# Four passes over a graph: own lists of gathered tiles for each pass, and preparations of the last pass moved into the max pass

**Profile.** How to read it: one execution, slowest core, us unless ns; L and a number is a source line. 1 busy time by engine, 2 the same in 40 slices (tenths; PEclk the granted TensorE clock), 3 DMA queues, 4 the chain that set the end, 5 groups by cost and what they waited for, 6 DMA issues and landing times.

```text
span 4078.9 us, 59682 instructions
## 1 busy us (share of the span) xinstructions
PE 3201.1 (78%) x22100; PEld 2252.7 (55%) x22100; DVE 1701.0 (42%) x3978; ACT 953.9 (23%) x2526; POOL 2316.9 (57%) x2287
## 2 busy tenths in 40 slices
PE   3688888888898989886667777767777775888877
PEld 2344444555567777774555555556555563544444
DVE  6456654233321222112455555555555552333223
ACT  2455554222220111101122222222222220000000
POOL 3665552656616666662655555556555544777775
PEclk6899999899999999998778767777777776988898
DMA  5444444656656666664333333333333337655553
GB/s 149 149 159 168 160 158 170 204 175 210 187 176 200 198 205 207 206 203 141 81 88 98 87 95 97 92 96 98 89 100 99 101 90 254 211 182 196 181 196 124
DMA packets 281637, 620.37 MB, mean 152 GB/s; under 512 B 58811, under 2 KB 192964, under 8 KB 273798
## 3 DMA queue, kind: packets, MB, share of 16 engines
q1 hardware_dynamic: 177222, 376.81, 27.2%
q0 software_dynamic: 102400, 238.30, 20.9%
q10 hardware_dynamic: 1728, 1.38, 0.1%
HBM read 472.17 MB, written 144.12 MB: 151 GB/s over the span
## 4 chain that ended last, share of the span: by engine, by line
PE 30%; issue 10%; another core or an unknown queue 5%; DVE 3%; ACT 2%; POOL 2%; DMA 1%; DVEq 1%; ACTq 0%; SPq 0%; POOLq 0%
PE banks L1716 9%; PE banks L1189 6%; PE banks L440 6%; PE banks L1208 3%; PE banks L1184 2%; POOL ring_of_rows L1783 2%; PE banks L1735 1%; PE banks L528 1%; PE banks L1103 1%; ACT arena L1355 1%; DVE arena L467 1%; ACT arena L1136 1%; DMA ring_of_rows<-message_pieces,span_sources 0%; DVE ring_of_rows L1289 0%
## 5 line engine op out<-in xcount | busy, mean ns | idle before, releaser
L1716 PE MATMUL banks<-arena 128*128 128x384 bf16 (+1 forms) x9457 | 1565.5, 314 | 140.0 <-issue 121.6
L1716 PEld LDWEIGHTS banks<-arena 128*128 128x128 bf16 x9457 | 921.1, 100 | 625.0 <-issue 233.1
L490 POOL DMA_INDIRECT arena<-tab_l,ring_of_rows x831 | 822.6, 990 | 660.2 <-PE banks L1189 371.7
L440 PE MATMUL banks<-arena 128*128 x1758 | 423.0, 348 | 381.3 <-issue 185.4
L1783 POOL DMA_INDIRECT ring_of_rows<-message_pieces,span_sources x432 | 464.9, 1076 | 251.8 <-issue 106.7
L1783 POOL DMA_INDIRECT arena<-h_pieces,span_sources x432 | 418.0, 968 | 310.6 <-issue 96.3
L440 PEld LDWEIGHTS banks<-arena 128*128 128x128 f32 x1758 | 328.1, 242 | 444.7 <-issue 443.2
L467 DVE TENSOR_TENSOR arena<-arena,banks 128x129 f32 x879 | 251.5, 286 | 565.7 <-PE banks L440 361.8
L1761 DVE TENSOR_TENSOR arena<-iota_bf,span_targets 128x768 bf16<-128x768 bf16 x234 | 129.9, 557 | 809.2 <-remote 343.4
L1783 POOL DMA_INDIRECT ring_of_rows<-x_pieces,span_sources x270 | 299.2, 1108 | 225.5 <-PE banks L1735 147.9
L1783 POOL DMA_INDIRECT ring_of_rows<-l_pieces,span_sources x270 | 265.2, 982 | 240.0 <-PE banks L1735 100.1
(11 more groups left out here) (246 smaller groups left out, 3078.7 us busy)
## 6 DMA issues: line engine op xcount, KB each, us to landing
arena<-edge_counts SPq DMA_DIRECT2D x84, 896.0 KB
arena<-edge_counts SPq DMA_DIRECT2D x84, 672.0 KB
edge_counts<-arena SPq DMA_DIRECT2D x34, 1568.0 KB
typed_counts<-arena SPq DMA_DIRECT2D x25, 1568.0 KB
arena<-scan_mask SPq DMA_DIRECT2D x208, 128.0 KB
arena<-typed_counts SPq DMA_DIRECT2D x25, 896.0 KB
arena<-typed_counts SPq DMA_DIRECT2D x25, 672.0 KB
arena<-tab_l,ring_of_rows POOLq DMA_INDIRECT x831
```

The costliest lines, as they stand in the source:

```text
L440: T.matmul(place(s, k.bank[:n_banks], cols), k.OH[:, s % OH_RING, :], k.RG[:, bass.ds(base, cols)], start=True, stop=True).then_inc(p.prod ...
L490: k.nc.gpsimd.indirect_dma_start(k.RG3[:, i % p.ring, at:at + width], None, table, bass.IndirectOffsetOnAxis(ap=k.SRC[:, i:i + 1], axis=0) ...
L1716: t = T.matmul(k.bank[i % N_SUMS][:, 0:rows.shape[-1]], counts[:, s, :], rows, start=s == 0 and n == 0, stop=s == NT - 1 and n == len(term ...
```

**Timings so far.**

| what | value |
|---|---|
| time, median of 3 runs | 4058.96 us (4049.77 to 4062.89) |
| the profiled execution's own time | 4082.83 us |
| its span in the trace | 4078.9 us |
| TensorE matmul busy | 3201.1 us (78%) |
| VectorE busy | 1701.0 us (42%) |
| ScalarE busy | 953.9 us (23%) |
| GpSimd busy | 2316.9 us (57%) |
| DMA moved | 620.37 MB, mean 152 GB/s |

**Task.**

```python
x = ln(x + L0(x))   # segment_sum(x[src], dst), two matmuls, inner layer norm
x = ln(x + L1(x))   # twice: segment_sum(l2norm(h)[src], dst), l2norm, matmuls (128 -> 256 -> 128)
x = ln(x + L2(x))   # segment_max(x[dst] @ Wd + x[src] @ Ws + weight * ww + bm, dst), two matmuls
x = ln(x + L3(x))   # segment_sum(where(type == 0, x[src] @ W_data.T + b_data,
                    #                   x[src] @ W_control.T + b_control), dst) + x @ W_self.T + b_self, relu
```

**Modification.** Each pass gets its own list of gathered tiles: `l0` and `l1a` 17 instead of 15, `l1b` 28 instead of 24, `l3` 22 instead of 24, so that `l3` has 27 matrix ("typed") tiles instead of 25. The count units of the typed tiles are spread over chunks 3 to 187 of the max pass, some chunks doing two. The slab pair of the first typed tile is loaded at chunks 150 and 156, the subtraction of its second type runs at chunks 176 and 180, and the first two one-hot batches of `l3` at 194 and 198. Source tiles 22 to 43 of `l3` are loaded at chunks 192 to 203, the others after the last step, in smaller loads with a semaphore per seven tiles; TensorE waits for each seven at the first typed tile. `l3` begins with seven stretches rather than 24 gathered steps. TensorE and VectorE no longer wait for the last stores of messages before `l3`. A scratch buffer has three parts instead of four.

```diff
-FEW = (1, 5, 8, 12, 15, 18, 21, 25, 28, 31, 34, 38, 41, 44, 46)
-MANY = tuple(sorted(FEW + (3, 9, 11, 17, 23, 27, 32, 42, 47)))
-GATHERED = {"l0": FEW, "l1a": FEW, "l1b": MANY, "l3": MANY}
+FEW = (1, 4, 7, 10, 13, 16, 18, 21, 24, 27, 30, 33, 36, 38, 41, 44, 46)
+MORE = tuple(sorted(FEW + (3, 12, 23, 32, 47)))
+MANY = tuple(sorted(MORE + (9, 15, 20, 26, 35, 40)))
+GATHERED = {"l0": FEW, "l1a": FEW, "l1b": MANY, "l3": MORE}
...
-TYPED_FROM = 3
+TYPED_FROM, TYPED_UNTIL = 3, 188
+FIRST_SLAB_AT = (150, 156)
+FIRST_TYPE_AT = (176, 180)
+FIRST_HOT_AT = (194, 198)
+SOURCES_AT = {192: ((22, 28),), 194: ((28, 35),), 196: ((35, 40),), 203: ((40, 42), (42, 44))}
+SOURCES_LAST = ((0, 7), (7, 14), (14, 21), (21, 22)), ((44, 47), (47, 48), (48, 49))
...
-LEAD, REST = {"l0": 4, "l1a": 2, "l1b": 2, "l3": 4}, 2
+LEAD, REST = {"l0": 4, "l1a": 2, "l1b": 2, "l3": 7}, 2
-FIRST_STEPS = {"l3": SPAN + BATCH}
...
-    if p.dense and p.layer in BEGUN and e in (k.nc.tensor, k.nc.vector):
+    if p.regular and p.layer in (*BEGUN, "l2") and e in (k.nc.tensor, k.nc.vector):
         return
...
+def typed_at(unit):
+    return TYPED_FROM + unit * (TYPED_UNTIL - TYPED_FROM) // (UNITS * len(TYPED))
+def typed_units(c):
+    return [divmod(unit, UNITS) for unit in range(UNITS * len(TYPED)) if typed_at(unit) == c]
...
+        for i, u in typed_units(c + 2) if p.regular else ():
+            if u % 2 == 0:
+                vector_typed_one_hots(k, 4 * i + u // 2)
+        if p.regular and c in FIRST_TYPE_AT:
+            vector_first_type(k, Plan(k, "l3", True), 0, FIRST_TYPE_AT.index(c))
+        if p.regular and c in FIRST_HOT_AT:
+            vector_rows_hot(k, Plan(k, "l3", True), FIRST_HOT_AT.index(c))
...
+        if p.regular and c in FIRST_SLAB_AT:
+            first_slab(FIRST_SLAB_AT.index(c))
+        for a, b in SOURCES_AT.get(c, ()) if p.regular else ():
+            for i in (len(TYPED) - 2, len(TYPED) - 1):
+                S.wait_ge(*typed_slab_stored(k, i))
+            load_messages(k, p, a, b)
...
-        early = [g for stage, g in p.due.values() if stage == "lo"]
-        for g in early:
-            load_messages(k, p, g)
+        for a, b in SOURCES_LAST[0]:
+            load_messages(k, p, a, b)
+        messages_stored(k, p, 43)
+        load_typed_slab(k, Plan(k, "l3", True), 1, 0)
+        for a, b in SOURCES_LAST[1]:
+            load_messages(k, p, a, b)
+        load_typed_slab(k, Plan(k, "l3", True), 1, 1)
...
-            if j == TYPED[0] and q == 0:
-                T.wait_ge(k.sem("park"), 16 * (PARKED + NG))
+            if j == TYPED[0]:
+                T.wait_ge(*messages_loaded(k, q))
```

More of the change, by code:

```diff
@@ L98 @@
 QUARTER = HALF_PAIRS // 2
-FEW = (1, 5, 8, 12, 15, 18, 21, 25, 28, 31, 34, 38, 41, 44, 46)
-MANY = tuple(sorted(FEW + (3, 9, 11, 17, 23, 27, 32, 42, 47)))
-GATHERED = {"l0": FEW, "l1a": FEW, "l1b": MANY, "l3": MANY}
+FEW = (1, 4, 7, 10, 13, 16, 18, 21, 24, 27, 30, 33, 36, 38, 41, 44, 46)
+MORE = tuple(sorted(FEW + (3, 12, 23, 32, 47)))
+MANY = tuple(sorted(MORE + (9, 15, 20, 26, 35, 40)))
+GATHERED = {"l0": FEW, "l1a": FEW, "l1b": MANY, "l3": MORE}
 COUNTED = tuple(j for j in range(NT) if j not in FEW)
-TYPED = tuple(j for j in range(NT) if j not in MANY)
+LEFT = tuple(j for j in range(NT) if j not in MANY)
+TYPED = tuple(j for j in range(NT) if j not in MORE)
 SPAN = 18
@@ L132 @@
 BATCH = 6
-LEAD, REST = {"l0": 4, "l1a": 2, "l1b": 2, "l3": 4}, 2
+JUNKS = 3
+LEAD, REST = {"l0": 4, "l1a": 2, "l1b": 2, "l3": 7}, 2
 TRAIL = {"l0": 14, "l1a": 14, "l1b": 7, "l3": 0}
-FIRST_STEPS = {"l3": SPAN + BATCH}
 BEGUN = {"l0": "l1a", "l1a": "l1b"}
@@ L260, in product_order @@
     steps = [(lead + each * (n * (SPAN + REST) + t + 1), ("rows", j, t)) for n, j in enumerate(GATHERED[layer]) for t in range(SPAN)]
-    order = [step for _, step in steps[:FIRST_STEPS.get(layer, 0)]]
-    del steps[:len(order)]
+    order = []
     for n, stretch in enumerate(stretches):
@@ L574, in scalar_squares @@
     for q, j in enumerate(gtiles(g)):
-        if q >= 4:
-            A.wait_ge(n.sem, at0 + q - 3)
-        t = A.activation(k.JUNK[:, q % 4, 0:width], src(j), ACT.Square, accum_out=k.SS[:, which, j:j + 1])
+        if q >= JUNKS:
+            A.wait_ge(n.sem, at0 + q - JUNKS + 1)
+        t = A.activation(k.JUNK[:, q % JUNKS, 0:width], src(j), ACT.Square, accum_out=k.SS[:, which, j:j + 1])
         if q + 1 < GROUPS[g]:
@@ L1079, in message_banks @@
     return (banks_of(g)[0], banks_of(g)[2]) if len(banks_of(g)) == 4 else banks_of(g)
-def typed_unit(c):
-    n = c - TYPED_FROM
-    return divmod(n, UNITS) if 0 <= n < UNITS * len(TYPED) else None
+def typed_at(unit):
+    return TYPED_FROM + unit * (TYPED_UNTIL - TYPED_FROM) // (UNITS * len(TYPED))
+def typed_units(c):
+    return [divmod(unit, UNITS) for unit in range(UNITS * len(TYPED)) if typed_at(unit) == c]
 def typed_slab_stored(k, i):
@@ L1110, in vector_typed_one_hots @@
     V = k.nc.vector
-    if quarter >= 4 * len(TYPED):
-        return
     i, part = divmod(quarter, 4)
@@ L1201, in tensor_l2 @@
         steps(k.slots[c][2])
-        if p.regular and typed_unit(c):
-            tensor_typed_counts(k, *typed_unit(c))
+        for i, u in typed_units(c)[:1] if p.regular else ():
+            tensor_typed_counts(k, i, u)
         T.wait_ge(k.sem("l2_scanned"), c + 1)
@@ L1209, in tensor_l2 @@
         t.then_inc(k.sem("l2_back"), 1)
+        for i, u in typed_units(c)[1:] if p.regular else ():
+            tensor_typed_counts(k, i, u)
         steps(k.slots[c][3])
@@ L1298, in vector_l2 @@
         message((c + 2) * CH + 3)
-        if p.regular and c + 2 >= TYPED_FROM and (c + 2 - TYPED_FROM) % 2 == 0:
-            vector_typed_one_hots(k, (c + 2 - TYPED_FROM) // 2)
+        for i, u in typed_units(c + 2) if p.regular else ():
[5 more added lines that the diff above has]
+            vector_rows_hot(k, Plan(k, "l3", True), FIRST_HOT_AT.index(c))
         steps(k.slots[c][3])
@@ L1355, in scalar_l2 @@
         A.copy(k.RG3[:, slot:slot + n, 0:H], wide(k.bank[BACK][:, 0:n * P], P)).then_inc(k.sem("l2_back_copied"), 1)
-        if p.regular and typed_unit(c):
-            scalar_typed_counts(k, *typed_unit(c))
+        for i, u in typed_units(c) if p.regular else ():
+            scalar_typed_counts(k, i, u)
         steps(k.slots[c][3])
@@ L1413, in store_typed, with first_slab @@
         S.dma_start(k.typed_dram[i], k.TSLAB[i % 2].rearrange("p s d -> p (s d)")).then_inc(typed_slab_stored(k, i)[0], 16)
+    def first_slab(h):
+        messages_stored(k, p, 23)
+        S.wait_ge(*typed_slab_stored(k, 0))
+        load_typed_slab(k, Plan(k, "l3", True), 0, h)
     load_mask(0)
@@ L1421, in sync_l2 @@
     for c in range(NCH):
-        if p.regular and typed_unit(c - 2) and typed_unit(c - 2)[1] == UNITS - 1:
-            store_typed(typed_unit(c - 2)[0])
-            load_keys(typed_unit(c - 2)[0] + 2)
+        for i, u in typed_units(c - 2) if p.regular else ():
+            if u == UNITS - 1:
+                store_typed(i)
+                load_keys(i + 2)
         if c + 2 < NCH:
@@ L1668, in slab_landed @@
     n = len(k.slabs[p.layer])
-    earlier = {"l1a": 0, "l1b": len(COUNTED[i % n::n]), "l3": len(COUNTED[i % n::n]) + len(TYPED[i % n::n])}[p.layer]
+    earlier = {"l1a": 0, "l1b": len(COUNTED[i % n::n]), "l3": len(COUNTED[i % n::n]) + len(LEFT[i % n::n])}[p.layer]
     return k.sem(f"slab_{i % n}_{h}"), 16 * (earlier + (2 if p.layer == "l3" else 1) * (i // n + 1))
@@ L2676, in dense_sync_l1b, with messages_stored, load_messages, messages_loaded @@
             load_nodes(g)
[L2682 to L2688, removed]
+def messages_stored(k, p, j):
+    for g in range(max(group_of(j) - 1, 0), group_of(j) + 1):
+        for what in ("l3", "l3b"):
+            k.nc.sync.wait_ge(*p.stored(what, g))
+def load_messages(k, p, a, b):
+    messages_stored(k, p, b - 1)
+    k.nc.sync.dma_start(k.YP[:, a:b, :], k.pieces["l3"].rearrange("(t p k) c -> p t (k c)", p=P, k=2)[:, a:b, :]).then_inc(
+        k.sem(f"load_messages_{a // POS}"), 16)
+def messages_loaded(k, q):
+    loads = sum(SOURCES_AT.values(), ()) + SOURCES_LAST[0] + SOURCES_LAST[1]
+    return k.sem(f"load_messages_{q}"), 16 * sum(a // POS == q for a, b in loads)
+def vector_first_type(k, p, i, h):
+    if i >= len(TYPED):
+        return
+    V, o, (a, b) = k.nc.vector, k.order, ((0, HALF), (HALF, NT))[h]
+    both, own = k.slabs["l3"][i % 2][:, a:b, :], k.slabs["l3"][i % 2][:, TYPED[i], :]
+    V.wait_ge(*slab_landed(k, p, i, h))
+    t = V.tensor_tensor(both, both, k.slabs1[i % 2][:, a:b, :], ALU.subtract)
+    if a <= TYPED[i] < b:
+        t.then_inc(o.sem, o.up())
+        V.wait_ge(o.sem, o.n)
+        t = V.tensor_tensor(own, own, k.IDB, ALU.subtract)
+    t.then_inc(k.sem("l3_slab"), 1)
 def load_typed_slab(k, p, i, h):
@@ L2735, in dense_vector_l3 @@
     V, o = k.nc.vector, k.order
[L2737 to L2749, removed]
     def sum_up(j):
@@ L2776, in node @@
             vector_invert(k, p, g, stage)
```

(8 more changed lines are left out.)

**Forecast.** The prediction took GpSimd's gathers and TensorE's matmuls to share the limit in the last pass, with GpSimd becoming the third pass's limit. Terms -15 - 6 - 25 + 12 - 60 = -94 us gave 3965 us, range 3910 to 4025.

**After the run.** Slower: a run takes 2.6% more time than it did.

The changed kernel took 4153.99 us (median of 9 executions, 4142.49 to 4195.69) against 4057.5 us before (10 executions, 4043.25 to 4078.5): ratio 1.0257, 95% interval 1.022 to 1.0293. It is slower. The profiled executions are nearer to each other than the medians: 4131.33 us (span 4127.3) against 4082.83 (span 4078.9).

The account below looks back on a forecast made before the run.

Parts of the forecast that it names:

- 46 us shorter that were forecast: First three passes: fewer matrix tiles and more gathered steps were to save 15, 6 and 25 us.
- the third pass, put at -25 us: `l1b`: four fewer matrix tiles save TensorE 35 us net; GpSimd becomes the limit, so 25 us of it is taken.
- The first two passes: `l0` and `l1a`: two matrix tiles each replaced by 36 gathered steps, -15 us (where counting goes too) and -6 us.
- The max pass: Max pass: 16 more count units, the first slab's subtraction and one-hots in its chain cost about +12 us.
- The way to end slower that was named: Max pass stretches 0.5 us in each of 208 chunks, 104 us: about 4080 us; slower overall given 0.07.
- The half sentence beside it: `l1b`, within the slower case: GpSimd keeps the third pass as long as it was.
- The last pass: `l3`: earlier first typed tile and 36 fewer gathers, allowing for part of the added matmuls, -60 us.
- The sum: Whole kernel: the terms for all five stretches add to -94 us, giving 3965 us; faster given 0.88.

**Why the prediction was wrong.**

**The main cause.** The change replaces matrix tiles of the first three passes by gathered steps, 36, 36 and 72 more, on the ground that TensorE is relieved. Those passes did not get the 46 us shorter that were forecast but grew by 13, 29 and 85 us in the traces, and putting their old lists back, with all else as changed, brought the kernel from 4153.99 to 4019.51 us, 0.9919 [0.9886, 0.9952] of the kernel before. Putting back only the third pass's list length (24 gathered tiles instead of 28) gave 4084.11 us. In the third pass the gathers themselves are the price: with 490 of its 504 left out, TensorE's work untouched, it took 608 us instead of 834; with their bytes brought by plain DMAs of SyncE into the same slots, 603 us.

**The step that failed: the third pass, put at -25 us.** The prediction set four matrix tiles less (65 us of TensorE) against 72 gathered steps of about 0.4 us each (29 us), and let GpSimd work at 1.2 to 1.27 us per gather, 600 to 640 us for 504. GpSimd keeps that only where a gather waits for nothing: the first 14 gathers of the pass start 1.25 us apart. Behind these, each waits for TensorE to free a slot, and the prediction put these waits at nothing. The spacing was 1.526 us with 432 gathers before and 1.498 with 504, and 1.545 with 432 again in the run with 24 tiles: it is a pace that the pass has, not slack that a shorter TensorE list uses up. Leaving out some 200 us of TensorE's matmuls in the third pass took it to 1.465 only, an eighth of the rows per gather to 1.510, two more slots to 1.472. So the length of the gathers' stretch is their number times about 1.5 us (1.465 to 1.545 in the seven traces in which the rows come by gathers): 72 more made the stretch of the gathers 95.6 us longer (753.4 against 657.8), whatever was taken off TensorE. The trace before already held the pace: 432 gathers in 658 us is 1.52 us each, well above the 1.25 that the prediction put under it, though the last pass was costed with 1.45 to 1.5.

**Why the pace is 1.5 and not 1.25 us, as far as it goes.** In the third pass TensorE issues, for some us at a time, only one or a few instructions every 0.70 us in runs of matmuls that wait for nothing; there were 79 such intervals before, 135 after, and 9 both without the gathers and with SyncE's DMAs in their place. Its clock falls to 1.2 GHz after such idle times (mean granted clock in the stretch of the gathers 0.98 before and 0.91 after; 1.00 from 1600 to 1700 us without the gathers). With the gathers, TensorE's signals that a step is done come late as well, and in bursts: 163 of 471 recorded ones within 0.06 us of the one before, though steps are at least 0.325 us apart, and some up to 7.8 us after the latest step. With the gathers left out, or with SyncE's DMAs in their place, each of the 504 signals came within 0.02 us of the end of its step. These signals are what GpSimd waits for before it reuses a slot. Its gathers paused 72 times for more than 0.7 us, mostly every 4 to 9 gathers, 136 us together, and 70 of the pauses ended within 0.3 us after such a signal, though the step that frees a slot began 5.1 us on average before the gather that reuses it. Without waits, 504 gathers 1.25 us apart would take 630 us and not 753. That the gathers on GpSimd cause the slow issue and the late signals is shown by taking them away; that the late signals make the pauses is read from the times in the traces; what in a gather holds TensorE up stays open. Their bytes do not (an eighth of them changed nothing).

**The first two passes: -15 and -6 us predicted, +13 and +29 measured.** Here the old lists alone brought back about 45 us of the trace. Their gathers, too, stood more than 1.25 us apart (1.76 and 1.52 us after), and 112 of their 118 pauses over 0.7 us ended within 0.3 us after a signal of TensorE, so the same account fits, but it was not tested there by removing gathers.

**The max pass: +12 us predicted, none seen.** It took 1398 us against 1416 with the 16 more count units, the first slab and the one-hots in it, and 1397 to 1427 in all eight traces with that work in it, so no cost can be told from its scatter. The way to end slower that was named, 0.5 us more in each of 208 chunks of this pass, did not happen. The half sentence beside it, that the third pass keeps its length, pointed to the right pass but not far enough: it grew by 85 us.

**The last pass: -60 us predicted, -61.6 measured.** TensorE entered it busy 51 of 65 us instead of 23 of 63, and 396 gathers 1.508 us apart replaced 432 at 1.533. In the traces this term held, because it went by the measured spacing and not by the floor: the pass took 639 to 659 us in all eight traces of the changed one, 714 in the one trace before. How much of that the median execution gains is less sure. With the old lists in the other passes, what is left of the change gained 38 us by the medians, 0.9919 [0.9886, 0.9952] of the kernel before.

**The sum.** -94 us was predicted; the medians differ by +96, the two traces by +48, and which passes hold the rest is not known. The last pass's -60 was near in the traces; the first three passes were put at -46 and cost 128 there.

**What to carry to other kernels.**

Cost a gathered step by the spacing at which its gathers ran in that very pass (here 1.5 us), not by the instruction's busy time or by its spacing while no gather waits for a slot (1.25 us); the difference need not be slack. Before moving work from an engine that looks busiest, see whether its idle time lies in "issue" or in waits on the engine that gets the work: here eight matrix tiles fewer on TensorE, with 144 gathers in their place, made three passes 128 us longer. When two engines seem to share a limit, leave one's instructions out and give the same bytes to another engine's queue: the pair of runs tells instruction, landing and bytes apart.

**What the runs showed of the hardware.**

- Indirect DMAs issued by GpSimd went with slow issue on TensorE: one or a few instructions per 0.70 us, for some us at a time, 135 such intervals (94 us) in 753 us with 504 gathers. With no gathers, or with 490 plain DMAs of SyncE at 270 GB/s, 9 were left, and TensorE was 99 to 100% busy. It did not depend on the rows per gather: 152 intervals with 16 rows, 135 with 128.
- In the same pass TensorE's semaphore updates at the end of a step came late and in bursts while GpSimd issued gathers: 163 of 471 within 0.06 us of the one before, up to 7.8 us after the latest step's end. With the gathers left out, or with SyncE's DMAs, each of 504 came within 0.02 us.
- A gather of 16 rows of 1536 bytes kept GpSimd busy 837 ns, one of 128 rows 949 ns.
- TensorE's fetching of instructions does not make these stretches by the trace: a 16 KB packet comes once per 256 of its instructions and takes about 0.96 us, and 14 of the 69 slow stretches after have the start of a packet between 3 us before them and 1 us behind them, no more than chance would give (17).
